# A gated attention and feed-forward stack on one core: first stage reordered, query and key weights folded into one product

## The chip, the cores and the metric

One core of one Trainium2 chip runs the whole kernel. The metric is device time in microseconds for one execution; lower is better. Engines are TensorE (PE), VectorE (DVE), ScalarE (ACT) and GpSimd (POOL); SyncE (SP) issues most of the DMAs.

## The reference, cut to what matters

Eight sequences of 256 tokens, 128 features. Four residual layers: causal single-head attention from normalised `x` against a context, a quantised feed-forward layer, 16-head attention, and a mixture of experts.

```python
x = x + tanh(g_xattn[0]) * L0_xattn(layernorm(x), ctx, ctx, WK, WQ, WV)   # changed part
x = x + tanh(g_ffn[0])   * L0_ffn(layernorm(x), ...)       # fake-quantised, global max of |x|
x = x + tanh(g_xattn[1]) * L1_xattn(layernorm(x), ctx, ctx, Wq, bq, Wk, bk, Wv, bv, We, be)
x = x + tanh(g_ffn[1])   * L1_ffn(layernorm(x), ...)       # top 2 of 8 experts

def L0_xattn(inputs_for_keys, inputs_for_values, inputs_for_queries, WK, WQ, WV):
    keys, values = inputs_for_keys @ WK, inputs_for_values @ WV
    queries = inputs_for_queries @ WQ
    scores = queries @ keys.T / sqrt(128)         # causal mask
    return softmax(scores) @ values
```

The first argument is the normalised `x`, so the keys come from `x` and the queries and values from the context. The values `v1` and keys `k1` of the third layer also come from the context alone, and the first stage computes them on the way.

## The kernel before, in words

Each engine has a program of its own, in a fixed order, and the programs meet through semaphores. Work runs in stages: A (the first attention), B (the feed-forward layer and the queries of the third layer), C (16-head attention with routing), D (experts). The change is in stage A.

Stage A is a software pipeline written as `step_a(s)` on each engine. `skewed` calls it for s = -1 to 1 written out, for s = 2 to 5 in a hardware loop of two steps a turn, and for s = 6 to 9 written out again. In step s an engine works on four batches: `m` = s+1 (inputs turned, projections), `s` (scores, softmax), `b` = s-1 (attention output into `x`, statistics) and `o` = s-2 (normalised rows `xn2` for stage B).

- TensorE, in this order: scores of s (`bank[4]`, from `qk0`), transposes of the probabilities of b, transposes of context and normalised rows of m (`bank[0]`, L1475 and L1477), attention of b, transposes of `xn2` of o (L1491), projections of m with `wq0` and `wk0` (`bank[1]`), value products of m for both attention layers (`bank[2]`, `wv0` and `wv1`), product with `wk1` (`bank[3]`). All products go through one helper, L1449.
- ScalarE: copies probabilities of b (L693), copies `cx_t` of m (L698), the two exponentials of s (L702, L704), copies `qk0` of m (L710), copies `v0` (L714), copies `xn2_t` of o (L717), makes `k_hi` of m (L723).
- VectorE: `first_rows` of batch s+2 (L952, normalised rows `xn1`), mask of s (L974), reciprocal of b, `xn2` of o (L926), row maxima of s (L988, L989), `amax` of o (L993), factor of b (L997), attention output of b into `x` (L1002), statistics of b (L933), in step 0 `weight_scales` (L913 to L921), copy of `v1` of m (L1012), variances of b (L941), `k_lo` of m (L1018).
- GpSimd: for each batch `rstd_of` (L497 adds eps, L500 raises to -0.5) once the variances are there, then the rounding of one chunk of feed-forward weights (L514, L517, L520). Ahead of that, at the start, four `rstd_of` for the four blocks of `x` and memsets of constants (L505 to L509). Behind it, `partition_all_reduce` (L544) for the global maximum with which stage B starts.
- SyncE loads the context of batch n once batch n-2 has been turned (`cx_turned`), with two zero fills of `sorted_rows` behind each load. After the last `k_lo` it issues the DMAs of `slot_keys` (L315). ScalarE's queue loads the five weights (L686).

At the start (step -1) VectorE waits for `x`, makes the statistics of block 0 (`first_norm`, L883 and L887), waits for its `rstd`, makes the rows of batch 0, then the statistics of the three other blocks, and the rows of batch 1. TensorE turns context and rows of batch 0 once both are there, and projects.

## Time and profile before

| | us |
|---|---|
| three timed runs, median (lowest to highest) | 395.38 (393.43 to 395.67) |
| the profiled execution, whole | 393.81 |
| its span, from first to last instruction | 392.1 |
| TensorE busy | 307.4 (78%) |
| VectorE busy | 261.1 (67%) |
| ScalarE busy | 202.0 (52%) |
| GpSimd busy | 161.4 (41%) |

The busy times are sums over the whole span, over stages with different limits. Times in the rows below are microseconds from the first instruction of the span, and come from the profiled execution, so they are to be set against its own 393.81 us.

### The profile page before, as it was taken

The page shows a single profiled execution, that of the slowest core. Times are in us where ns is not written, and L with a number is a line of the kernel's source. Part 1 is how long each engine was busy: PE and PEld are TensorE (multiplying, and loading weights), DVE is VectorE, ACT ScalarE, POOL GpSimd, SP SyncE. Part 2 cuts the span into 40 slices and gives each one's busy share as a digit, 9 for nine tenths or more (in the row PEclk, how much of TensorE's full clock was granted, in tenths as well). Part 3 has the DMA queues.
Part 4 walks back from the last instruction along what each step waited for, and adds up shares of the span by engine and source line. Part 5 has one row for each costly group of instructions (what it writes and reads, how often), then busy time and mean ns, then how long its engine had stood idle before and what let it go on. Part 6 is the DMA issues. An engine that isn't in the chain of part 4 may idle for free.

```text
span 392.1 us, 7394 instructions
## 1 busy us (share of the span) xinstructions
PE 307.4 (78%) x2316; PEld 248.3 (63%) x2317; DVE 261.1 (67%) x870; ACT 202.0 (52%) x411; POOL 161.4 (41%) x293
## 2 busy tenths in 40 slices
PE   1898972633577899999999999986698999999800
PEld 0787751103235678777877787763587999999800
DVE  4788885998865988787979797947275232223216
ACT  1465742739434667655665656565244453443504
POOL 4613351802627001407173634535627654544510
PEclk9999995655556999999999999999599999999965
DMA  7766725551100111102010101003745788777155
GB/s 200 273 244 235 273 37 72 85 114 18 30 10 2 40 23 27 36 17 54 22 49 22 50 22 48 9 22 101 215 140 180 227 244 256 220 231 240 36 169 172
DMA packets 30618, 43.76 MB, mean 112 GB/s; under 512 B 5075, under 2 KB 24086, under 8 KB 30198
## 3 DMA queue, kind: packets, MB, share of 16 engines
q1 hardware_dynamic: 25798, 35.71, 31.9%
q0 software_dynamic: 3008, 6.23, 5.1%
q10 hardware_dynamic: 1776, 1.38, 1.1%
q8 instruction: 18, 0.29, 0.3%
q14 instruction: 18, 0.15, 0.2%
HBM read 21.99 MB, written 15.01 MB: 94 GB/s over the span
## 4 chain that ended last, share of the span: by engine, by line
PE 41%; POOL 17%; issue 17%; DVE 13%; DMA 7%; ACT 3%; DVEq 1%; POOLq 0%; SPq 0%; ACTq 0%
PE bank L1449 37%; POOL y_rows L670 11%; DMA k_all<-k_hi 4%; DVE nmax L1191 2%; POOL k_all L315 2%; DMA y_in<-y_rows 2%; DVE xn L926 2%; POOL sorted_rows L617 2%; PE bank L1697 1%; PE bank L1709 1%; POOL x L558 1%; DMA x<-in_x 1%; POOL rstd L500 1%; DVE h L1105 1%; PE bank L1491 1%
## 5 line engine op out<-in xcount | busy, mean ns | idle before, releaser
L833 ACT ACTIVATE probs<-bank 128x512 f32<-128x512 f32 x128 | 71.0, 596 | 43.9 <-PE bank L1449 43.4
L1191 DVE TENSOR_REDUCE nmax<-bank 128x2 f32<-128x512 f32 x128 | 81.9, 680 | 5.3 <-PE bank L1449 4.6
L844 ACT ACTIVATE hid<-bank,wbuf 128x256 f32<-128x256 f32 x92 | 39.6, 474 | 50.8 <-PE bank L1449 50.8
L670 POOL DMA_INDIRECT y_rows<-yout,to_row x46 | 44.2, 960 | 40.2 <-DVE yout L1398 32.3
L1449 PE MATMUL bank<-q_st,k_quad 128*128 128x256 f32 x256 | 55.4, 306 | 0.8 <-ACT probs L833 0.7
L1449 PE MATMUL bank<-k_quad,q_st 128*128 128x256 f32 x256 | 53.7, 297 | 2.2 <-DVE nmax L1191 1.1
L1449 PE MATMUL bank<-xg_t,wbuf 128*128 128x256 f32 x184 | 45.7, 393 | 2.4 <-issue 1.8
L1449 PEld LDWEIGHTS bank<-q_st,k_quad 128*128 128x128 f32 x256 | 38.1, 190 | 11.9 <-ACT probs L833 11.2
L1449 PE MATMUL bank<-wbuf,hid 128*128 128x128 f32 x368 | 45.0, 275 | 0.5 <-DVE yout L1398 0.5
L1449 PEld LDWEIGHTS bank<-k_quad,q_st 128*128 128x128 f32 x256 | 40.7, 198 | 4.5 <-DVE nmax L1191 2.0
L1449 PEld LDWEIGHTS bank<-wbuf,hid 128*128 128x128 f32 x368 | 43.0, 192 | 0.8 <-DVE yout L1398 0.7
L1449 PEld LDWEIGHTS bank<-xg_t,wbuf 128*128 128x128 f32 x184 | 34.3, 196 | 7.1 <-issue 3.2
L617 POOL DMA_INDIRECT sorted_rows<-token_row,place x32 | 31.6, 987 | 14.9 <-issue 8.4
L497 POOL TENSOR_TENSOR var_eps<-mv,eps_row 128x2 f32<-128x2 f32 (+1 forms) x20 | 4.1, 205 | 76.1 <-DVE mv L941 73.3
L1449 PE MATMUL bank<-probs,v_st 128*32 128x256 f32 x512 | 34.3, 385 | 0.7 <-ACT probs L833 0.7
L1382 DVE COPY xg_t<-bank 128x256 f32<-128x256 f32 x23 | 9.8, 425 | 30.5 <-PE bank L1764 30.4
L1398 DVE TENSOR_TENSOR yout<-bank,wbuf 128x256 f32<-128x256 f32 x23 | 9.8, 424 | 20.3 <-PE bank L1449 20.3
L1449 PEld LDWEIGHTS bank<-probs,v_st 128*32 128x32 f32 x512 | 13.4, 109 | 10.6 <-ACT probs L833 1.0
L586 POOL TENSOR_TENSOR v_st<-v,bv 128x64 f32<-128x64 f32 x32 | 9.2, 322 | 23.5 <-PE bank L1449 23.3
L1449 PE MATMUL bank<-xq,wgu_t 128*128 128x512 bf16 (+1 forms) x23 | 10.3, 577 | 8.8 <-DVE xq L1058 6.2
L1211 DVE TENSOR_TENSOR q_st<-bank,q_st 128x512 fp32r<-128x512 f32 x16 | 11.0, 686 | 9.2 <-PE bank L1449 9.2
L1449 PE MATMUL bank<-wd_t,hq 128*128 128x128 bf16 (+1 forms) x48 | 5.8, 310 | 13.6 <-DVE hq L1111 13.6
(237 smaller groups left out, 588.7 us busy)
## 6 DMA issues: line engine op xcount, KB each, us to landing
wbuf<-in_moe_pack SPq DMA_DIRECT2D x23, 578.0 KB, 4.1
sorted_rows<-zeros SPq DMA_DIRECT2D x15, 572.0 KB, 4.2
k_quad<-k_all SPq DMA_DIRECT2D x64, 48.0 KB
xg<-sorted_rows SPq DMA_DIRECT2D x23, 132.0 KB, 3.5
ctx_in<-in_ctx SPq DMA_DIRECT2D x8, 128.0 KB, 2.7
x<-in_x SPq DMA_DIRECT2D x4, 256.0 KB, 4.7
k_all<-k_hi SPq DMA_DIRECT2D x16, 64.0 KB
k_all<-k_lo SPq DMA_DIRECT2D x16, 64.0 KB
```

Of the source, the lines that this page charges most:

```text
L315: eng.dma_start(k_all[32 * j + 8 * s:32 * j + 8 * s + 8, g, :].bitcast(F32), src[r0:r0 + 8, :].bitcast(F32)).then_inc(sem(f"k_slotted{s // ...
L586: pool.tensor_tensor(dst[:, :, :, 48 * r:48 * r + 8], heads(v1f[:, ds(s.n * SEQ + i * P, P)]), heads(bv1[:, :]), ALU.add)\
L617: pool.indirect_dma_start(out=sorted_rows[:, :], out_offset=bass.IndirectOffsetOnAxis(ap=place[:, c:c + 1], axis=0), in_=token_row[b % 3][ ...
L670: pool.indirect_dma_start(out=y_rows[:, :], out_offset=bass.IndirectOffsetOnAxis(ap=to_row[n % 4][:, i:i + 1], axis=0), in_=yout[n % 3][:, ...
L833: act.activation(probs[quad % 2][:, j, :, :], bank[2 + j % 2][:, :] .rearrange("p (r s) -> p r s", r=2), ACT.Exp, scale=SC1)\
L844: act.activation(hid[n % 2][:, ch, :], bank[ch][:, 0:SLOT], ACT.Gelu, bias=wbuf[n % WB][:, B1P + ch:B1P + ch + 1]).then_inc(sem("gelued"), 1)
L926: return dve.tensor_scalar(out, src, mv[par][:, i, 0:1], rstd[par][:, i:i + 1], ALU.subtract, ALU.mult)
L1191: dve.tensor_reduce(nmax[m.par][:, gp, qt, :, j], bank[QUERY_BANKS[u % 3]][:, :].rearrange("p (r s) -> p r s", r=2), AX.X, ALU.max, negate ...
L1211: dve.tensor_tensor(qs, bank[5][:, :].rearrange("p (g s) -> p g s", g=2), qs.bitcast(F32), ALU.add).then_inc(sem("q_shifted"), 1)
L1382: dve.tensor_copy(xg_t[n % 2][:, :], bank[6][:, 0:SLOT]).then_inc(sem("xg_t_ready"), 1)
L1398: dve.tensor_tensor(yout[n % 3][:, :].rearrange("p (i d) -> p i d", d=DM), bank[5][:, 0:SLOT].rearrange("p (i d) -> p i d", d=DM), wbuf[n ...
L1449: return pe.matmul(out, lhsT, rhs, start=start, stop=stop, **kw)
```

## The change

The product of query and key weights is formed once at the start (`wqk`), and the context is projected with it alone; the scores then take the normalised rows as turned (`cx_t`). Normalised rows of batches 2 to 7 are made by GpSimd. ScalarE copies `v1`. `k_lo` of batch s is made in step s instead of s-1. `first_norm` of blocks 2 and 3 moves to step 0 and `weight_scales` to step 1. At the start TensorE runs warm-up products on constants, turns the context as soon as it has landed, and makes the value products ahead of the transposes of the rows. Semaphores of `x` and `y` loads are shared (`block_landed`).

```diff
-        qk0 = [sb(f"qk0_{i}", [P, 512], scope=a) for i in range(2)]
+        w0_t = sb("w0_t", [P, 2 * DM], scope=a)
+        wqk = sb("wqk", [P, DM], scope=a)
+        q0 = [sb(f"q0_{i}", [P, SEQ], scope=a) for i in range(2)]
...
# GpSimd
-            for k in range(TILES // BT):
+            def first_rstd(k):
                 rstd_of(LN1 + k + 1, mv1[:, BT * k:BT * k + BT, :], var_eps[k % 2], rstd1[:, BT * k:BT * k + BT], BT)
+            def first_rows(n):
+                pool.wait_ge(sem("cx_turned"), n - 1)
+                pool.wait_ge(sem("rstd_done"), LN1 + n // 2 + 1)
+                for i in range(2):
+                    j = 2 * n + i
+                    ins = pool.tensor_scalar(xn1[n % 2][:, i, :], x[:, j * P:(j + 1) * P], mv1[:, j, 0:1],
+                                             rstd1[:, j:j + 1], ALU.subtract, ALU.mult)
+                ins.then_inc(sem("xn1_ready"), 1)
+            first_rstd(0)
...
+            for k in range(1, TILES // BT):
+                first_rstd(k)
+                if k == 1:
+                    first_rows(2)
...
             for b in range(BATCH):
+                if b + 3 < BATCH:
+                    first_rows(b + 3)
                 rstd_of(LN2 + b + 1, mv[b % 2], var_eps[b % 2], rstd[b % 2], 2)
...
# ScalarE
+            def first_a():
+                act.wait_ge(sem("first_turned"), 1)
+                act.activation(cx_t[0][:, 0:256], bank[0][:, 0:256], ACT.Copy).then_inc(sem("first_copied"), 1)
+                act.wait_ge(sem("first_turned"), 2)
+                act.activation(w0_t[:, :], bank[7][:, 0:2 * DM], ACT.Copy).then_inc(sem("first_copied"), 1)
+                act.wait_ge(sem("first_turned"), 3)
+                act.activation(wqk[:, :], bank[7][:, 2 * DM:3 * DM], ACT.Copy).then_inc(sem("first_copied"), 1)
+                act.wait_ge(sem("v_projected"), 1)
+                act.activation(v0[0][:, :], bank[2][:, 0:256], ACT.Copy).then_inc(sem("v0_ready"), 1)
+                act.wait_ge(sem("cx_turned"), 1)
+                act.activation(cx_t[0][:, 256:512], bank[0][:, 256:512], ACT.Copy).then_inc(sem("cx_ready"), 1)
+                act.activation(v1[:, 0:2, :].rearrange("p i n -> p (i n)"), bank[2][:, 256:512], ACT.Copy)\
+                   .then_inc(sem("v1_ready"), 1)
+                act.wait_ge(sem("k1_projected"), 1)
+                act.wait_ge(sem("cols_set"), 1)
+                act.activation(k_hi[:, 0:SEQ], bank[3][:, 0:256], ACT.Identity,
+                               bias=cols[:, BKC:BKC + 1]).then_inc(sem("k_hi_done"), 1)
...
-                    act.activation(qk0[m.par][:, :], bank[1][:, :], ACT.Copy).then_inc(sem("qk0_ready"), 1)
+                    act.activation(q0[m.par][:, :], bank[1][:, 0:256], ACT.Copy).then_inc(sem("q0_ready"), 1)
...
                     act.activation(v0[m.par][:, :], bank[2][:, 0:256], ACT.Copy).then_inc(sem("v0_ready"), 1)
+                    act.activation(v1[:, :, :].rearrange("p i n -> p (i n)")[:, ds(m.n * SEQ, SEQ)],
+                                   bank[2][:, 256:512], ACT.Copy).then_inc(sem("v1_ready"), 1)
...
# VectorE
                     first_rows(0, 0)
-                    for k in range(1, 4):
-                        first_norm(k)
+                    first_rows(1, 1)
                     dve.wait_ge(sem("cols_turned"), 1)
                     dve.tensor_copy(cols[:, :], bank[6][:, 0:64]).then_inc(sem("cols_set"), 1)
-                    first_rows(1, 1)
-                elif (s + 2).valid:
-
-                    dve.wait_ge(sem("rstd_done"), LN1 + 4)
-                    wait(dve, sem("cx_turned"), s.n + 1)
-                    first_rows((s + 2).n, s.par)
+                    first_norm(1)
...
+                    dve.wait_ge(sem("k_hi_done"), s.n + 1)
+                    dve.scalar_tensor_tensor(k_lo[:, ds(s.n * SEQ, SEQ)], bank[3][:, 0:256], cols[:, BKC:BKC + 1],
+                                             k_hi[:, ds(s.n * SEQ, SEQ)].bitcast(F32), ALU.add, ALU.subtract)\
+                       .then_inc(sem("k_split"), 2)
...
                 if is_step(s, 0):
+                    first_norm(2)
+                    first_norm(3)
+                if is_step(s, 1):
                     weight_scales()
-                if m.valid:
-                    dve.wait_ge(sem("v0_ready"), m.n + 1)
-                    dve.tensor_copy(v1[:, :, :].rearrange("p i n -> p (i n)")[:, ds(m.n * SEQ, SEQ)],
-                                    bank[2][:, 256:512]).then_inc(sem("v1_ready"), 1)
...
# TensorE
+            def warm_up(n):
+                ones_zeros = ident[:, :].bitcast(BF16)
+                for _ in range(n):
+                    mm(bank[4][:, 0:2 * P], ones_zeros[:, 0:P], ones_zeros)
+            def first_products():
+                warm_up(7)
+                ct = cx_t[0][:, 0:256]
+                pe.wait_ge(sem("ctx_landed0"), 16)
+                for i in range(2):
+                    ins = pe.transpose(bank[0][:, P * i:P * i + P], ctx_in[0][:, i, :], ident[:, :])
+                ins.then_inc(sem("first_turned"), 1)
+                warm_up(7)
+                pe.wait_ge(sem("wqk_landed"), 32)
+                for i, w in enumerate((wq0, wk0)):
+                    ins = pe.transpose(bank[7][:, P * i:P * i + P], w[:, :], ident[:, :])
+                ins.then_inc(sem("first_turned"), 1)
+                warm_up(2)
+                pe.wait_ge(sem("first_copied"), 2)
+                mm(bank[7][:, 2 * P:3 * P], w0_t[:, 0:P], w0_t[:, P:2 * P]).then_inc(sem("first_turned"), 1)
+                pe.wait_ge(sem("wa_landed"), 48)
+                pe.wait_ge(sem("first_copied"), 1)
+                for i in range(2):
+                    mm(bank[2][:, P * i:P * i + P], ct[:, P * i:P * i + P], wv0[:, :])
+                for i in range(2):
+                    ins = mm(bank[2][:, 256 + P * i:256 + P * i + P], ct[:, P * i:P * i + P], wv1[:, :])
+                ins.then_inc(sem("v_projected"), 1)
+                pe.wait_ge(sem("rows_landed"), 32)
+                pe.transpose(bank[6][:, 0:64], rows[:, :], ident[0:64, 0:64]).then_inc(sem("cols_turned"), 1)
+                pe.wait_ge(sem("xn1_ready"), 1)
+                for i in range(2):
+                    ins = pe.transpose(bank[0][:, 256 + P * i:256 + P * i + P], xn1[0][:, i, :], ident[:, :])
+                ins.then_inc(sem("cx_turned"), 1)
+                pe.wait_ge(sem("first_copied"), 3)
+                mm(bank[1][:, 0:256], wqk[:, :], ct).then_inc(sem("q0_projected"), 1)
+                mm(bank[3][:, 0:256], wk1[:, :], ct).then_inc(sem("k1_projected"), 1)
+                pe.wait_ge(sem("cx_ready"), 1)
...
-                    mm(bank[4][:, 0:128], qk0[s.par][:, 0:128], qk0[s.par][:, 256:384])
-                    mm(bank[4][:, 128:384], qk0[s.par][:, 128:256], qk0[s.par][:, 256:512])\
+                    mm(bank[4][:, 0:128], q0[s.par][:, 0:128], xt[:, 0:128])
+                    mm(bank[4][:, 128:384], q0[s.par][:, 128:256], xt)\
...
-                    mm(bank[1][:, 0:256], wq0[:, :], ct)
-                    mm(bank[1][:, 256:512], wk0[:, :], xt).then_inc(sem("qk0_projected"), 1)
+                    mm(bank[1][:, 0:256], wqk[:, :], ct).then_inc(sem("q0_projected"), 1)
```

## Rows read from the trace of the kernel before

**Rows 1.** Busy time of each engine in one inner step: stretch, length, then engines.

```profile
core 0: us, PE busy (x) PEld busy (x) DVE busy (x) ACT busy (x) POOL busy (x), PEclk, DMA share, GB/s
31.07:36.74 5.67, 4.98 (x33) 4.30 (x33) 4.68 (x20) 3.52 (x12) 1.88 (x6) 1.00 0.60 231
```

**Rows 2.** Waits, 25.49 to 53: total us, times, longest.

```profile
DVE v L1012 <- ACT v L714: 2.7, 5, 0.6
```

**Rows 3.** Chain of waits, end of the first stage: start, us, what.

```profile
56.81 0.16 DVE mv L941
...
57.04 0.20 POOL var_eps L497
...
57.31 0.71 POOL rstd L500
58.05 0.61 DVE xn L926 x2
...
61.86 0.61 DVE xn L926 x2
```

**Rows 4.** Timeline of VectorE, steps 6 and 7: start, us, what.

```profile
48.68 0.67 DVE L926 TENSOR_SCALAR xn<-x,mv,rstd 128x128 f32<-128x128 f32 x2
...
52.75 0.48 DVE L1018 SCALAR_TENSOR_TENSOR k_lo<-bank,cols,k_hi 128x256 fp32r<-128x256 f32 x1
53.15 0.55 DVE L974 SCALAR_TENSOR_TENSOR scores<-bank,causal 128x384 f32<-128x384 f32 x1
...
53.73 0.79 DVE L926 TENSOR_SCALAR xn<-x,mv,rstd 128x128 f32<-128x128 f32 x2
...
55.54 0.61 DVE L1002 SCALAR_TENSOR_TENSOR x<-bank,rinv,x 128x128 f32<-128x128 f32 x2
```

**Rows 5.** Timeline of all engines and queues, start to step 2.

```profile
0.81 0.44 SPq L344 DMA_DIRECT2D ctx_in<-in_ctx  x1
...
2.85 0.45 ACTq L686 DMA_DIRECT2D wk<-in_L_xattn_Wk  x1
...
7.48 0.60 DVE L952 TENSOR_SCALAR xn<-x,mv_first,rstd_first 128x128 f32<-128x128 f32 x2 [1.45 <-POOL rstd_first L500]
7.99 0.87 DVE L883 BATCH_NORM_STATS2 stats<-x 128x6 f32<-128x128 f32 x4
...
8.22 0.66 PE L1475 MATMUL bank<-ident,ctx_in 128*128 128x128 f32 x2 [8.22 <-DVE xn L952]
...
8.89 0.38 DVE L887 BATCH_NORM_AGGREGATE mv_first<-stats 128x2 f32<-128x6 f32 x4
...
14.49 0.83 PE L1449 MATMUL bank<-qk 128*128 128x128 f32 x4
...
17.38 0.94 DVE L913 TENSOR_REDUCE w_amax<-wq_in 128x6 f32<-128x768 f32 x1
...
19.11 0.24 DVE L921 TENSOR_SCALAR sd_row<-ident,w_scale 128x128 f32<-128x128 f32 x1
...
20.62 0.55 DVE L974 SCALAR_TENSOR_TENSOR scores<-bank,causal 128x384 f32<-128x384 f32 x1
...
26.31 0.62 DVE L926 TENSOR_SCALAR xn<-x,mv,rstd 128x128 f32 x2
```

**Rows 6.** Groups by form of TensorE, 8 to 14.4, then 26 to 53.

```profile
L1449 PE MATMUL bank<-cx_t,wk 128*128 128x256 f32 x4 | 2.1, 624 | 0.0
...
L1449 PE MATMUL bank<-cx_t,wq 128*128 128x256 f32 x10 | 3.0, 380 | 0.0
```

**Rows 7.** Groups by form of GpSimd, 0 to 104: busy us, mean ns, idle before.

```profile
L514 POOL TENSOR_SCALAR w_tmp<-wq_in,w_inv 128x128 f32<-128x128 f32 x6 | 2.3, 375 | 0.0
...
L544 POOL PARTITION_ALL_REDUCE amax<-amax x1 | 0.4, 377 | 5.8 <-issue 5.8
```

**Rows 8.** Groups by form of ScalarE, 15 to 64.

```profile
L704 ACT ACTIVATE probs<-scores,nmax 128x256 f32<-128x256 f32 x8 | 3.9, 493 | 0.0
...
L714 ACT ACTIVATE v<-bank 128x256 f32<-128x256 f32 x7 | 2.7, 381 | 1.5 <-PE bank L1449 1.5
```

**Rows 9.** From issue to landing: the context (one tile), a weight (DMA view).

```profile
DMA to landing us min/median/max: 2.2/2.7/3.8
...
wk<-in_L_xattn_Wk ACTq DMA_DIRECT2D x1, 64.0 KB, 3.9
```

More of the change, by code:

```diff
@@ L694, in step_a @@
                        .then_inc(sem("probs0_t_ready"), 1)
-                if m.valid:
+                if is_step(s, -1):
+                    first_a()
+                elif m.valid:
                     act.wait_ge(sem("cx_turned"), m.n + 1)
                     wait(act, sem("k1_projected"), m.n - 1)
+                    wait(act, sem("scored"), m.n - 1)
                     act.activation(cx_t[m.par][:, :], bank[0][:, :], ACT.Copy).then_inc(sem("cx_ready"), 1)
@@ L707, in step_a @@
                 if m.valid:
-                    act.wait_ge(sem("qk0_projected"), m.n + 1)
+                    act.wait_ge(sem("q0_projected"), m.n + 1)
                     wait(act, sem("scored"), m.n - 1)
-                    act.activation(qk0[m.par][:, :], bank[1][:, :], ACT.Copy).then_inc(sem("qk0_ready"), 1)
-                if m.valid:
+                    act.activation(q0[m.par][:, :], bank[1][:, 0:256], ACT.Copy).then_inc(sem("q0_ready"), 1)
+                if m.valid and not is_step(s, -1):
                     act.wait_ge(sem("v_projected"), m.n + 1)
@@ L718, in step_a @@
                        .then_inc(sem("xn2_t_ready"), 1)
-                if m.valid:
-                    if isinstance(s.it, int) and s.n == -1:
-                        act.wait_ge(sem("cols_set"), 1)
+                if m.valid and not is_step(s, -1):
                     act.wait_ge(sem("k1_projected"), m.n + 1)
@@ L861, in scale_sums @@
             def scale_sums(k):
-                act.wait_ge(sem(f"y_landed{k}"), 16)
+                act.wait_ge(sem(f"block_landed{k}"), 32)
                 for j in range(2):
@@ L1412, in add_sums @@
             def add_sums(n, k):
-                dve.wait_ge(sem(f"y_landed{k}"), 16)
+                dve.wait_ge(sem(f"block_landed{k}"), 32)
                 for j in range(2):
@@ L1469, in step_a @@
                     ins.then_inc(sem("probs0_turned"), 1)
+                if start:
+                    first_products()
+                    return
                 if m.valid:
@@ L1493, in step_a @@
                 if m.valid:
-                    if start:
-                        pe.wait_ge(sem("rows_landed"), 32)
-                        pe.transpose(bank[6][:, 0:64], rows[:, :], ident[0:64, 0:64]).then_inc(sem("cols_turned"), 1)
-                        pe.wait_ge(sem("wa_landed"), 80)
                     pe.wait_ge(sem("cx_ready"), m.n + 1)
-                    wait(pe, sem("qk0_ready"), m.n)
-                    mm(bank[1][:, 0:256], wq0[:, :], ct)
-                    mm(bank[1][:, 256:512], wk0[:, :], xt).then_inc(sem("qk0_projected"), 1)
+                    wait(pe, sem("q0_ready"), m.n)
+                    mm(bank[1][:, 0:256], wqk[:, :], ct).then_inc(sem("q0_projected"), 1)
                 if m.valid:
```

22 lines of the change are left out of this document (8 added, 14 removed).

## The prediction

> **What bounds the kernel now.** I read the busy time of each engine in one step of the first stage, then who waited for whom in that stage, then the chain of waits over its end, then VectorE's own timeline of one step, and at last the start, instruction by instruction. The first stage runs batch by batch: step s scores batch s, attends batch s-1 and normalises batch s-2 for the next stage. In the step from 31.07 to 36.74 us TensorE is busy 4.98 of 5.67 us, VectorE 4.68 and ScalarE 3.52 [rows 1]: no engine is full, so a ring of hand-offs sets the step. The waits name one of them: VectorE's copy of the values waits 0.5 to 0.6 us in each of five steps for ScalarE's copy of its half of the same bank [rows 2]. The chain over the end of the stage shows the ring that stays when that is gone: VectorE ends the variances of batch 6 at 56.97, GpSimd adds eps and takes the power (57.04 to 58.02), VectorE starts that batch's normalised rows (`xn2`) at 58.05 [rows 3]. That answer of GpSimd's costs VectorE 1.08 us. In the inner steps it lies today beside `first_rows` and k_lo, which VectorE runs in that time.
>
> So `xn2` of batch n is my anchor. It starts at 26.31 for batch 0 [rows 5], at 53.73 for batch 5 [rows 4] and at 58.05 for batch 6 [rows 3]. What follows it there (batch 7, then the feed-forward stage) is a line of dependent work, and I let a shift of the anchor pass to the end.
>
> **The change, part by part.**
>
> *Folded weights.* One projection of 256 columns goes from each step. A projection is two instructions; ten instructions took 3.0 us at the fast level, 0.6 a projection [rows 6], and neighbours overlap in part. TensorE has some 0.7 us a step idle already [rows 1], so this alone gives between 0 and 0.45 us a step; I take it as cover for the rest and give it no term. The copy of the projections on ScalarE shrinks from 512 to 256 columns.
>
> *Copies of the values on ScalarE.* 256 columns take 0.38 us there [rows 8]. With the shorter projection copy ScalarE's 3.52 us become about 3.7 in a step of 4.8 or more, so it is hidden. Queued behind it are the copy of `xn2` and k_hi, which nobody needs before the next step. VectorE loses its copy and the 0.5 us wait ahead of it.
>
> *Normalised rows on GpSimd.* VectorE loses two instructions (0.60 us [rows 5]). GpSimd gains two a batch. Its nearest row is L514, 128x128 with one column as operand, at 0.375 us [rows 7]; I take 0.4, or 0.8 a batch. Behind them is queued `rstd` of the next batch. GpSimd has 1.88 us of work in a step of 5.67 [rows 1], and after an `rstd` VectorE does not hand it the next variances for about 3.7 us, of which weight rounding takes 1.2. There is room for 2.5 us of rows.
>
> *k_lo a step later.* Same instruction, 0.40 us from its start to that of the next [rows 4], now between the row maxima and `amax`. TensorE's product for k1 of the next batch now waits for it, but has scores, transposes, attention and value products ahead of it; hidden.
>
> *The new step.* In step 7 of the trace VectorE has neither rows nor value copy: `xn2` at 53.73 with maxima and `amax` behind it, the attention output at 55.54, variances to 56.97, and the next `xn2` at 58.05 [rows 3, 4]. That is the ring, 4.32 us; k_lo adds 0.40. I take 4.8 us a step, with 0.08 for GpSimd's extra work. Another ring is shorter: scores on TensorE (0.83 [rows 5]), mask, `xn2` and maxima on VectorE (from 53.15 to before the attention output at 55.54, without `amax`: an estimated 2), two exponentials on ScalarE, the wider 0.49 [rows 4, 8], and the copy of the projection (0.4), about 4.1 to 4.3. From batch 0 to batch 6 the anchor takes 31.74 us now and 6 x 4.8 = 28.8 after: 2.9 us gained. From below the step has 4.3 (another 3 us); from above 5.05, what batch 4 to 5 took with the value copy and its wait still in (48.68 to 53.73 [rows 4]), which leaves 1.4.
>
> *The start.* Today the normalised rows start at 7.48, TensorE's first transposes at 8.22, and scores of batch 0 at 14.49 [rows 5]. Four projection instructions took 2.1 us there against 1.2 later (four tenths of 3.0 [rows 6]): these durations are those of TensorE's 1.2 GHz level, while the record of the clock says 1.00 for all of that time. After, the context is transposed when it has landed, between 3.0 and 4.6 us (issued at 0.81, landing 2.2 to 3.8 [rows 9]); I take 4.0. Two transposes 0.7, seven warm-up products an estimated 1.5, two transposes of weights 0.5, ScalarE's copy 0.4, the weight product 0.5: 7.6 us. The last weight landed by 6.8 (issued at 2.85, 3.9 later [rows 9]) and is no wait. Then the value products, as many columns as two projections: 1.2 us at the fast level, 2.1 at the slow. The rows of batch 0, ready at 8.1 as now, wait for TensorE: their transposes end at 9.3 or 10.3. Products for q0 and k1, again 1.2 or 2.1, then k_hi and q0 copies on ScalarE one after the other, about 0.8: scores at 11.3 or 13.2. TensorE worked some 6 us before it ran fast today; after, the warm-ups start at about 2.3, so I take 11.5, near the fast end. That is 3.0 us earlier.
>
> Then VectorE's own list counts: mask of batch 0 at 12.4, maxima and k_lo to 14.0, and the norms of blocks 2 and 3, moved here out of the start, at 1.2 each (four statistics from 7.99, 0.87, plus 0.38 [rows 5]): mask of batch 1 at 16.5, against 20.62. Step 1 then has the weight scales (17.38 to 19.3, 1.9 us [rows 5]), moved from step 0: 3.3 us of other work, 1.9, and GpSimd's 1.08 put `xn2` of batch 0 at 22.8, against 26.31: 3.5 us gained. At the slow level throughout, 1.7 less.
>
> *Rest.* The first reduction on GpSimd comes after 5.8 us idle [rows 7], begun when its last `rstd` ended. A loading step that starts when GpSimd reaches it moves with it. The Trainium skill, GPSIMD Engine Reference, says that the first call of a freshly loaded kernel pays about 6 us; by that too the wait would move with the stage, and no run here shows its cause. The slotting of keys by DMA starts with the last k_lo, so it moves with the stage too.
>
> *Sum.* 3.5 + 2.9 = 6.4 us. The profiled execution took 393.81 us (span 392.1 and 1.7 around it), so it would be 387.4. The three timed runs (393.43, 395.38, 395.67) and this one have a mean of 394.6; from that I forecast 388.2.
>
> **A rule against the change.** VectorE's pair of `xn2` instructions took 0.79 us at 53.73 with GpSimd's weight rounding beside it, and 0.60 at 58.05 without [rows 3, 4]; so work on GpSimd can cost VectorE 0.19 us. The Trainium skill, SBUF — State Buffer, in "Who interferes with whom", has one port pair shared by the two as an exclusive lock, held for the whole instruction, so that the loser blocks; by it the moved rows would be paid by VectorE in full where they meet its fast forms. The trace agrees that they meet and shows half such a block.
>
> **Rivals.** (a) *The moved rows still cost VectorE their time*, 2 x 0.375 in each of six steps, 4.5 us back: 392.7. For: the 0.19 us above. Against: the rows fall beside k_lo, `amax` and the attention output, not beside `xn2`. (b) *The start stays slow*: warm-up products hold the queue and the level does not rise in time; gain 4.7, time 389.9. (c) *GpSimd becomes the bound, and the kernel is slower*: it takes `rstd` of a batch only after the rows of a later one. A power on four columns takes it about a microsecond, so an instruction of two column operands may cost far more than 0.375. Its room is 2.5 us; beyond that each microsecond of rows costs 6. The gain of 6.4 is gone at 3.6 us a batch, 1.8 an instruction; at 2.2 an instruction the time is 388.2 + 6 x 1.9 = 399.6. Only L514 speaks against it. (d) *The gain stops at the feed-forward stage*, because GpSimd's first reduction starts at 67.66 whatever came before (a load of fixed end): 394.6. The idle time of 5.8 us without releaser is for it, that it begins with GpSimd's arrival against.
>
> **How the numbers follow.** Forecast with its own spread 0.60, (a) 0.10, (b) 0.17, (c) 0.05, (d) 0.08. A measurement here tells about 1% (4 us) from no change. Faster by over 1% means under 390.6: most of the forecast and of (b), 0.70. Within 1%: (a), (d), the tail of the forecast, 0.25. Slower: 0.05, all (c). The range takes the early end of a ring of 4.4 us a step with a fast start, 385.2, and reaches (a) on the other side: 385.2 to 392.9.
>
> **What would show it.** Right: `xn2` starts some 4.8 us apart, each 1.1 us behind its variances, with GpSimd's power in between; scores of batch 0 near 11.5; the last `xn2` near 55.5 instead of 61.86 [rows 3]; GpSimd's first reduction 5.8 us behind its last `rstd`; everything after shifted alike. Wrong: `xn2` over 5.2 us apart; GpSimd's rows over 1 us each; products at the start at 0.6 us as now; the first reduction still at 67.7.

## The result and the profile after

| | before | after |
|---|---|---|
| median of the timed runs (20 each, same chips), us | 395.42 | 393.03 |
| lowest to highest, us | 393.43 to 397.95 | 391.15 to 395.29 |
| ratio to before, 95% interval | | 0.994 (0.9921 to 0.9959) |
| the profiled execution (span), us | 393.81 (392.1) | 392.89 (391.1) |
| start of `xn2` of batch 0 and of batch 7, us | 26.31, 61.86 | 26.64, 59.20 |

The kernel became faster by 0.6%, 2.4 us by the medians; I had forecast 6.4. In the table of experiments below, the ratios leave out slow executions, those over 1.5% above the fastest of the same kernel (four of e2's twelve, one of e9's six), while the medians are of all. The anchor of the prediction tells where the difference lies: the loop of the first stage gained what was forecast, the start gained nothing.

The timeline of the kernel after, all engines, from TensorE's value products and GpSimd's constants to GpSimd's first reduction (start us, us, engine, line, operation, count, idle time before it and what ended that):

```profile
6.91 1.06 PE L1484 MATMUL bank<-wv,cx_t 128*128 128x128 f32 x8
...
7.40 0.30 POOL L519 MEMSET we_pad<- 128x256 f32 x1
7.45 3.62 DVE L995 TENSOR_SCALAR xn<-x,mv_first,rstd_first 128x128 f32<-128x128 f32 x4 [1.45 <-POOL rstd_first L502]
7.65 0.52 POOL L521 MEMSET sel_qhi<- 128x512 f32 x1
...
8.11 0.51 POOL L521 MEMSET sel_qlo<- 128x512 f32 x1
8.58 1.83 POOL L523 MEMSET neg_max_pad<- 128x1024 f32 x2
...
10.62 0.44 PE L1522 MATMUL bank<-ident,xn 128*128 128x128 f32 x2 [2.45 <-DVE xn L995]
...
12.85 1.62 PE L1484 MATMUL bank<-cx_t,q 128*128 128x128 f32 x4 [0.93 <-ACT q L753]
...
14.62 0.56 DVE L1011 SCALAR_TENSOR_TENSOR scores<-bank,causal 128x384 f32<-128x384 f32 x1 [2.22 <-PE bank L1484]
...
17.02 1.91 PE L1484 MATMUL bank<-wv,cx_t 128*128 128x128 f32 x8
...
20.39 0.56 DVE L1011 SCALAR_TENSOR_TENSOR scores<-bank,causal 128x384 f32<-128x384 f32 x1 [1.81 <-PE bank L1484]
...
26.64 0.67 DVE L969 TENSOR_SCALAR xn<-x,mv,rstd 128x128 f32 x2 [0.72 <-POOL rstd L502]
...
27.61 1.57 POOL L514 TENSOR_SCALAR xn<-x,mv_first,rstd_first 128x128 f32<-128x128 f32 x2
...
65.32 0.38 POOL L565 PARTITION_ALL_REDUCE amax<-amax  x1 [6.16 <-issue]
```

See the row at 7.45. The four instructions that make the rows of batches 0 and 1 start as before (7.48 [rows 5]), but take 3.62 us. The first two, the rows of batch 0, end at 10.56, 0.15 us behind GpSimd's five memsets (8.58 + 1.83 = 10.41). Before, these memsets ran behind all four `rstd_of` of the start. Now they stand behind the first alone, beside these rows. TensorE, which had run at its fast level (eight value products in 1.06 us), waits 2.45 us for the rows, and its scores of batch 0 take 1.62 us where they took 0.83 [rows 5]. The view by stretches shows the granted clock beside it (length, busy time of each engine with its count, granted clock, DMA):

```profile
core 0: us, PE busy (x) PEld busy (x) DVE busy (x) ACT busy (x) POOL busy (x), PEclk, DMA share, GB/s
...
8.00:10.60 2.60, 0.17 (x1) 0.03 (x1) 2.60 (x3) 0.38 (x1) 2.41 (x4) 1.00 0.85 195
10.60:12.80 2.20, 1.30 (x6) 0.85 (x6) 1.76 (x11) 1.50 (x6) 0.24 (x2) 0.93 0.47 146
12.80:16.00 3.20, 2.47 (x8) 1.81 (x8) 1.35 (x4) 0.73 (x4) 2.58 (x3) 0.50 0.85 349
16.00:20.00 4.00, 3.99 (x16) 3.67 (x17) 2.51 (x17) 2.22 (x8) 2.35 (x4) 0.58 0.82 326
...
31.53:36.34 4.81, 4.50 (x33) 3.87 (x33) 4.00 (x18) 3.53 (x12) 3.66 (x8) 1.00 0.69 271
...
273.40:391.00 117.60, 92.90 (x612) 84.38 (x611) 41.69 (x176) 46.08 (x111) 54.39 (x60) 0.88 0.64 190
```

TensorE is busy 0.17 of 2.60 us behind 8.00, and from 12.8 to 20 us the granted clock is 0.50 to 0.58, its 1.2 GHz level. So step 0 runs with value products at 1.91 us instead of 1.06, and mask of batch 1 waits for TensorE until 20.39. The inner step is the one of the forecast: 4.81 us against 5.67 [rows 1], VectorE busy 4.00 instead of 4.68, GpSimd 3.66 instead of 1.88. The last row is the last stage; I come back to it below.

The waits from 26 to 53 us (total us, times, longest):

```profile
DVE xn L969 <- POOL rstd L502: 2.8, 6, 0.7
```

And the chain of waits over the end of the stage:

```profile
57.89 0.16 DVE mv L984
...
58.12 0.29 POOL var_eps L499
...
58.47 0.70 POOL rstd L502
...
59.20 0.61 DVE xn L969 x2
```

The wait for ScalarE's value copy [rows 2] is gone, and `xn2` itself now waits for GpSimd's power, as forecast; the same hand-off of 1.1 us as in [rows 3] ends the stage.

### The profile page after: what moved, and what is told of

It reads as the page before. It is cut to its first block, busy times and chain, and to the rows that moved or that the text cites. A ratio compares the mean times of both kernels' runs of the same rounds, so it can differ in the third digit from the quotient of the medians.

```text
span 391.1 us, 7392 instructions
## 1 busy us (share of the span) xinstructions
PE 310.8 (79%) x2321; PEld 249.7 (64%) x2321; DVE 258.0 (66%) x850; ACT 203.2 (52%) x422; POOL 171.6 (44%) x305
## 4 chain that ended last, share of the span: by engine, by line
PE 39%; issue 18%; DVE 18%; POOL 17%; DMA 3%; ACT 3%; POOLq 0%; DVEq 0%; SPq 0%; ACTq 0%
PE bank L1484 35%; POOL y_rows L691 11%; DVE nmax L1226 2%; DMA y_in<-y_rows 2%; POOL sorted_rows L638 2%; POOL rstd L502 2%; DVE xn L969 2%; DVE h L1111 1%; DVE amax L1099 1%; PE bank L1770 1%; POOL x L579 1%; PE bank L1782 1%; DMA x<-in_x 1%; DVE xn L995 1%; DVE x L1043 1%
## 5 line engine op out<-in xcount | busy, mean ns | idle before, releaser
L1484 PE MATMUL bank<-xg_t,wbuf 128*128 128x256 f32 x184 | 47.5, 404 | 2.4 <-issue 1.8
L1484 PEld LDWEIGHTS bank<-xg_t,wbuf 128*128 128x128 f32 x184 | 35.3, 203 | 7.7 <-issue 3.3
L1484 PEld LDWEIGHTS bank<-probs,v_st 128*32 128x32 f32 x512 | 13.4, 109 | 10.6 <-ACT probs L876 1.0
```

Source lines behind the costliest of these rows:

```text
L1484: return pe.matmul(out, lhsT, rhs, start=start, stop=stop, **kw)
```

## The experiments

Each kernel was timed against the kernel before on its own chip. "First" and "last" are the starts of `xn2` of batches 0 and 7; "step" is the mean of the four steps from batch 1 to batch 5. These three come from one execution of each kernel, the profiled one.

| | first | step | last | median / before, us | ratio (95%) |
|---|---|---|---|---|---|
| before | 26.31 | 5.48 | 61.86 | | |
| after | 26.64 | 4.74 | 59.20 | 393.03 / 395.42 | 0.994 (0.9921 to 0.9959) |
| e1 | 23.90 | 4.69 | 57.15 | 391.43 / 395.05 | 0.991 (0.9877 to 0.9942) |
| e2 | 28.54 | 4.72 | 61.81 | 393.3 / 395.05 | 0.9911 (0.9873 to 0.9949) |
| e3 | 29.22 | 5.51 | 64.90 | 396.87 / 395.05 | 1.0043 (1.0013 to 1.0072) |
| e4 | 22.91 | 4.74 | 55.35 | 389.07 / 395.05 | 0.9873 (0.9821 to 0.9925) |
| e5 | 22.21 | 4.74 | 54.77 | 388.53 / 396.38 | 0.9814 (0.9769 to 0.9859) |
| e6 | 22.67 | 4.84 | 55.37 | 389.74 / 396.38 | 0.9857 (0.9814 to 0.99) |
| e7 | 22.27 | 4.96 | 56.74 | 391.11 / 396.38 | 0.9874 (0.9829 to 0.9919) |
| e8 | 27.05 | 4.74 | 59.60 | 391.44 / 396.38 | 0.989 (0.9841 to 0.9939) |
| e9 | 22.54 | 4.85 | 55.57 | 388.92 / 395.05 | 0.9816 (0.9777 to 0.9856) |
| e10 | 23.43 | 4.96 | 58.11 | 390.82 / 395.05 | 0.9899 (0.9867 to 0.9931) |
| e12 | 23.34 | 5.00 | 58.14 | 390.28 / 395.05 | 0.9882 (0.9848 to 0.9915) |
| e13 | 22.25 | 4.55 | 53.19 | 385.64 / 395.05 | 0.9755 (0.971 to 0.98) |

### Are the memsets what holds the start?

**e1: the five memsets moved out of the start**, behind the rows of batch 3; the rest is the kernel after.

```diff
             first_rstd(0)
-            pool.memset(we_pad[:, :, :], 0.0).then_inc(sem("consts_set"), 1)
-            for n in ("qhi", "qlo"):
-                pool.memset(sel[n][:, :, :].bitcast(F32), 0.0).then_inc(sem("p_const"), 1)
-            for i in range(2):
-                pool.memset(neg_max_pad[i][:, :, :, :, :].bitcast(F32), 0.0).then_inc(sem("p_const"), 1)
...
                 if b + 3 < BATCH:
                     first_rows(b + 3)
+                if b == 0:
+                    pool.memset(we_pad[:, :, :], 0.0).then_inc(sem("consts_set"), 1)
+                    for n in ("qhi", "qlo"):
+                        pool.memset(sel[n][:, :, :].bitcast(F32), 0.0).then_inc(sem("p_const"), 1)
+                    for i in range(2):
+                        pool.memset(neg_max_pad[i][:, :, :, :, :].bitcast(F32), 0.0).then_inc(sem("p_const"), 1)
```

> The changed kernel, with GpSimd's five memsets (we_pad, sel, neg_max_pad) moved from behind its first rstd to behind the rows of batch 3. Theory L (the memsets keep VectorE's normalised rows of batches 0 and 1 from running: 3.62 us for four instructions in the changed kernel): the four take 1.2 us, end by 8.7 instead of 11.07, TensorE turns the rows of batch 0 near 8.1 instead of 10.62, its idle stretch of 2.5 us is gone and it keeps the durations of the fast level, so scores of batch 0 near 10.5 instead of 12.85 and in 0.83 instead of 1.62 us; xn2 of batch 0 near 23 instead of 26.64; ratio to the kernel before 0.983 to 0.986. Rival (the four instructions are slow for another reason, such as a DMA into x beside them): they still take over 3 us and the ratio stays at 0.994.

The timeline of e1:

```profile
7.41 1.11 DVE L996 TENSOR_SCALAR xn<-x,mv_first,rstd_first 128x128 f32<-128x128 f32 x4 [1.45 <-POOL rstd_first L502]
...
19.59 0.51 DVE L959 TENSOR_REDUCE w_amax<-wd_in 128x1 f32<-128x352 f32 x1
...
19.77 0.53 POOL L554 MEMSET sel_qlo<- 128x512 f32 x1
...
20.14 1.97 DVE L962 TENSOR_SCALAR w_scale<-w_amax 128x7 f32<-128x7 f32 x1
...
20.23 1.85 POOL L556 MEMSET neg_max_pad<- 128x1024 f32 x2
...
24.63 0.44 PE L1571 MATMUL bank<-ident,xn 128*128 128x128 f32 x2 [2.79 <-DVE xn L970]
...
25.71 1.91 PE L1485 MATMUL bank<-wv,cx_t 128*128 128x128 f32 x8
```

The rows take 1.11 us instead of 3.62, and the first anchor comes 2.74 us earlier than after the change. But the time fell less than expected (0.991 against 0.983 to 0.986): the memsets now stand beside `weight_scales`, and there they do the same thing again. The `tensor_scalar` that makes `w_scale`, seven columns wide, takes 1.97 us, and ends with the memsets at 22.1. TensorE then waits 2.79 us for `xn2`, and falls to the slow level: the step from 23.90 to 29.72 takes 5.82 us. The `tensor_reduce` at 19.59, beside the same memsets, takes 0.51 us as it does without them.

**e3: the counter-test, in the kernel before.** Its five memsets are moved to behind its first `rstd_of`, where the change has them; nothing else is touched.

```diff
             for k in range(TILES // BT):
                 rstd_of(LN1 + k + 1, mv1[:, BT * k:BT * k + BT, :], var_eps[k % 2], rstd1[:, BT * k:BT * k + BT], BT)
-            pool.memset(we_pad[:, :, :], 0.0).then_inc(sem("consts_set"), 1)
-            for n in ("qhi", "qlo"):
-                pool.memset(sel[n][:, :, :].bitcast(F32), 0.0).then_inc(sem("p_const"), 1)
-            for i in range(2):
-                pool.memset(neg_max_pad[i][:, :, :, :, :].bitcast(F32), 0.0).then_inc(sem("p_const"), 1)
+                if k == 0:
+                    pool.memset(we_pad[:, :, :], 0.0).then_inc(sem("consts_set"), 1)
+                    for n in ("qhi", "qlo"):
+                        pool.memset(sel[n][:, :, :].bitcast(F32), 0.0).then_inc(sem("p_const"), 1)
+                    for i in range(2):
+                        pool.memset(neg_max_pad[i][:, :, :, :, :].bitcast(F32), 0.0).then_inc(sem("p_const"), 1)
```

> The kernel before, with nothing changed but the place of GpSimd's five memsets: behind its first rstd, as in the changed kernel. Theory L: VectorE's first pair of rows (0.60 us) ends near 10.5 instead of 8.08, the whole start moves by 2.4 us, ratio 1.006 to 1.007. Rival: GpSimd is idle there and the rows still take 0.60 us, ratio 1.000 or a little under.

```profile
7.54 0.30 POOL L506 MEMSET we_pad<- 128x256 f32 x1
7.59 3.11 DVE L953 TENSOR_SCALAR xn<-x,mv_first,rstd_first 128x128 f32<-128x128 f32 x2 [1.45 <-POOL rstd_first L500]
...
10.85 0.66 PE L1476 MATMUL bank<-ident,ctx_in 128*128 128x128 f32 x2 [10.85 <-DVE xn L953]
```

That is the timeline of e3. The two instructions that took 0.60 us [rows 5] take 3.11, and TensorE's first transposes move from 8.22 to 10.85. The last anchor is 3.04 us later and the median 1.8, a ratio a little under the expected 1.006. So this one placement, by itself, makes the kernel before slower.

**e4: one memset stays.** As e1, but the memset of `we_pad` (0.30 us) stays behind the first `rstd_of`.

```diff
             first_rstd(0)
             pool.memset(we_pad[:, :, :], 0.0).then_inc(sem("consts_set"), 1)
-            for n in ("qhi", "qlo"):
-                pool.memset(sel[n][:, :, :].bitcast(F32), 0.0).then_inc(sem("p_const"), 1)
-            for i in range(2):
-                pool.memset(neg_max_pad[i][:, :, :, :, :].bitcast(F32), 0.0).then_inc(sem("p_const"), 1)
```

The four taken away here stand where e1 has them.

> The changed kernel with one memset (we_pad, 0.30 us) left behind the first rstd and the four others moved as in e1. If the loss goes by what stands in the queue: the four rows of VectorE take 1.2 us plus about 0.3, TensorE turns the rows near 8.3, within 0.4 us of e1. If the meeting as such costs a fixed stall: nearly the 2.4 us of the changed kernel.

The timeline of e4:

```profile
7.37 0.30 POOL L519 MEMSET we_pad<- 128x256 f32 x1
7.43 1.11 DVE L996 TENSOR_SCALAR xn<-x,mv_first,rstd_first 128x128 f32<-128x128 f32 x4 [1.45 <-POOL rstd_first L502]
...
19.42 1.71 DVE L962 TENSOR_SCALAR w_scale<-w_amax 128x7 f32<-128x7 f32 x1
```

One short memset beside the rows costs them nothing that the trace shows: 1.11 us either way. The queue of memsets behind it is what costs. `w_scale` is still held, 1.71 us. TensorE then idles 2.52 us, but here it kept its level, so that the next step takes 4.89 us instead of 5.82. The first anchor, at 22.91, is 1.0 us earlier than in e1, and most of that has nothing to do with memsets: scores of batch 0 are already 0.72 us earlier (10.32 against 11.04), since TensorE reached its fast durations at 5.4 us instead of about 8, before the memset at 7.37. This moment differs from one profiled execution to the next with the same start code (scores of batch 0 at 11.16 in e5 below, at 10.30 in e6), so a difference under 1 us in the first anchor says little.

**e5: the memsets where VectorE has no fast instruction.** Four of them go ahead of the first `rstd_of`, where GpSimd waits for statistics anyway, and the fifth behind the rows of batch 2, beside VectorE's statistics.

```diff
-            first_rstd(0)
             pool.memset(we_pad[:, :, :], 0.0).then_inc(sem("consts_set"), 1)
             for n in ("qhi", "qlo"):
                 pool.memset(sel[n][:, :, :].bitcast(F32), 0.0).then_inc(sem("p_const"), 1)
-            for i in range(2):
-                pool.memset(neg_max_pad[i][:, :, :, :, :].bitcast(F32), 0.0).then_inc(sem("p_const"), 1)
+            pool.memset(neg_max_pad[0][:, :, :, :, :].bitcast(F32), 0.0).then_inc(sem("p_const"), 1)
+            first_rstd(0)
...
                 if k == 1:
                     first_rows(2)
+                    pool.memset(neg_max_pad[1][:, :, :, :, :].bitcast(F32), 0.0).then_inc(sem("p_const"), 1)
```

> The changed kernel, with four of the five memsets ahead of GpSimd's first rstd, in the 2.5 us in which it waits for the first variances, and the fifth behind its rows of batch 2. There VectorE runs no tensor_scalar beside them. Theory: the rows of VectorE take 1.1 us, w_scale on 128x7 takes 0.17 instead of the 1.97 and 1.71 us of e1 and e4, TensorE's idle stretch in step 1 shortens from 2.8 (e1) and 2.5 (e4) to about 1 us and it stays at the fast level; xn2 of batch 0 near 21.2, the last xn2 near 53.7; ratio 0.978 to 0.983. Rival (w_scale waits for its weights, not for GpSimd): it stays at 1.7 us and the time is that of e4.

The timeline of e5:

```profile
7.35 1.12 DVE L995 TENSOR_SCALAR xn<-x,mv_first,rstd_first 128x128 f32<-128x128 f32 x4 [1.45 <-POOL rstd_first L502]
...
11.16 0.89 PE L1484 MATMUL bank<-cx_t,q 128*128 128x128 f32 x4 [0.93 <-ACT q L753]
...
16.07 0.53 DVE L1011 SCALAR_TENSOR_TENSOR scores<-bank,causal 128x384 f32<-128x384 f32 x1
...
20.25 0.17 DVE L961 TENSOR_SCALAR w_scale<-w_amax 128x7 f32<-128x7 f32 x1
...
22.21 0.67 DVE L969 TENSOR_SCALAR xn<-x,mv,rstd 128x128 f32 x2 [0.72 <-POOL rstd L502]
...
54.77 0.60 DVE L969 TENSOR_SCALAR xn<-x,mv,rstd 128x128 f32<-128x128 f32 x2 [0.32 <-POOL rstd L502]
```

With no memset beside a `tensor_scalar` of VectorE, scores of batch 0 start at 11.16 (forecast: 11.5), mask of batch 1 at 16.07 (16.5), `xn2` of batch 0 at 22.21 (22.8) and of batch 7 at 54.77 (55.5). My expectation for e5 itself, 21.2 and 53.7, was 1 us too early. The change with its memsets here is 1.9% faster than before, three times the gain of the change as made. e5 is the base of all that follows.

### What are the warm-up products worth?

**e8: e5 without them.**

```diff
-                for _ in range(n):
+                for _ in range(0):
                     mm(bank[4][:, 0:2 * P], ones_zeros[:, 0:P], ones_zeros)
```

> e5 without the sixteen warm-up products. If they bring TensorE to the fast level early: the value products at the start take 1.9 instead of 1.1 us, q0 and k1 2.1 instead of 1.2, scores of batch 0 1.5 to 2 us later, loss 1.5 to 3 us. Rival: TensorE stays slow for other reasons, or VectorE's list hides it; loss under 0.5 us.

The timeline of e8:

```profile
6.97 2.08 PE L1484 MATMUL bank<-wv,cx_t 128*128 128x128 f32 x8 [0.57 <-DMA wk<-in_L_xattn_Wk]
...
20.81 0.56 DVE L1011 SCALAR_TENSOR_TENSOR scores<-bank,causal 128x384 f32<-128x384 f32 x1 [2.49 <-PE bank L1484]
```

All of step 0 runs at the durations of the slow level, and the first anchor is 4.84 us later than in e5. The profiled executions, 393.75 and 388.77 us, differ by as much (4.98), but that of e8 lies 2.3 above its median, and the medians differ by 2.9 us only. So the warm-ups are worth some 3 to 5 us; six executions of each don't say it nearer.

**e2: e1 without warm-ups** asked the same of another base.

> As e1, without the sixteen warm-up products. If the warm-ups bring TensorE to its fast level early: without them the value products take 1.9 us instead of 1.06, scores of batch 0 come 1.5 to 2 us later than in e1, and the whole is 1.5 to 2 us slower than e1. Rival (the warm-ups only fill the queue): the same start or an earlier one, the same time.

Its first anchor is 4.64 us later than e1's (28.54 against 23.90), as in e8. But its interval holds e1's ratio, so the times don't tell the two apart, and I rest nothing on it.

### Which part makes the shorter step?

**e6: the rows of batches 2 to 7 back on VectorE**, where the kernel before has them, in e5.

```diff
-                if b + 3 < BATCH:
-                    first_rows(b + 3)
...
+                elif (s + 2).valid:
+                    dve.wait_ge(sem("rstd_done"), LN1 + (2 if is_step(s, 0) or is_step(s, 1) else 4))
+                    wait(dve, sem("cx_turned"), s.n + 1)
+                    first_rows((s + 2).n, s.par)
```

> e5 with the rows of batches 2 to 7 back on VectorE, at the head of the step as in the kernel before. If the ring variances, GpSimd's rstd, xn2 sets the step, 0.60 us of rows go into VectorE's idle time of 0.3 to 0.7 a step: xn2 spaced by 4.8 to 5.0, loss against e5 0 to 1.5 us in all. If moving the rows is what shortened the step: 5.3 us or more a step, loss over 3 us.

**e7: the copy of `v1` back on VectorE**, in e5.

```diff
-                    act.activation(v1[:, :, :].rearrange("p i n -> p (i n)")[:, ds(m.n * SEQ, SEQ)],
-                                   bank[2][:, 256:512], ACT.Copy).then_inc(sem("v1_ready"), 1)
...
+                if m.valid and not start:
+                    dve.wait_ge(sem("v0_ready"), m.n + 1)
+                    dve.tensor_copy(v1[:, :, :].rearrange("p i n -> p (i n)")[:, ds(m.n * SEQ, SEQ)],
+                                    bank[2][:, 256:512]).then_inc(sem("v1_ready"), 1)
                 if b.valid:
                     variances_of(b.n + (LN2 + 1), b.par, 2)
```

> e5 with the copy of v1 of batches 1 to 7 back on VectorE, behind the statistics, waiting for ScalarE's v0. If that copy and its wait are what the old ring held: xn2 spaced by 5.3 to 5.6 us, 0.5 to 0.8 a step more than e5, loss 3 to 4.5 us over six steps. If VectorE's idle time takes it too: under 1 us in all.

**e10: both back**, the edits of e6 and e7 together.

> e5 with both the rows (e6) and the copy of v1 (e7) back on VectorE. Each alone cost little (xn2 spaced by 4.84 and 4.96 against 4.74). If they share one idle time on VectorE, the wait for rstd (0.3 to 0.6 us a step): the two together are 5.2 to 5.5 us a step, loss 3 to 5 us. If each costs only its own 0.1 to 0.2: 5.05 a step, loss 2 us.

**e12: both back, and `k_lo` as well**, one step earlier behind the variances as before. What is left of the change in the loop is the folded product with its shorter copy.

```diff
-                    dve.wait_ge(sem("k_hi_done"), s.n + 1)
-                    dve.scalar_tensor_tensor(k_lo[:, ds(s.n * SEQ, SEQ)], bank[3][:, 0:256], cols[:, BKC:BKC + 1],
-                                             k_hi[:, ds(s.n * SEQ, SEQ)].bitcast(F32), ALU.add, ALU.subtract)\
-                       .then_inc(sem("k_split"), 2)
...
                     variances_of(b.n + (LN2 + 1), b.par, 2)
+                if m.valid:
+                    dve.wait_ge(sem("k_hi_done"), m.n + 1)
+                    dve.scalar_tensor_tensor(k_lo[:, ds(m.n * SEQ, SEQ)], bank[3][:, 0:256], cols[:, BKC:BKC + 1],
+                                             k_hi[:, ds(m.n * SEQ, SEQ)].bitcast(F32), ALU.add, ALU.subtract)\
+                       .then_inc(sem("k_split"), 2)
```

> e5 with rows, copy of v1 and k_lo all back where they were: what is left of the change is the folded product, the new start and the moved norms and weight scales. If the fold gives nothing: 5.6 to 5.7 us a step as in the kernel before. If it gives 0.4: 5.2 to 5.3.

Against e5's step of 4.74 us, rows on VectorE cost 0.10, the value copy 0.22, both 0.22, and with `k_lo` 0.26. They don't add up, since each only uses slack that the others leave. e10 and e12 both came out below everything that I had expected of them (5.05 and 5.2), and e7 between its two cases. Against 5.48 before, e12 has 5.00: with the fold and its shorter copy alone, these four steps keep two thirds of their gain (0.48 of 0.74). The view by stretches of e12:

```profile
23.34:30.03 6.69, 5.92 (x30) 5.22 (x31) 4.77 (x22) 3.47 (x10) 2.33 (x8) 0.74 0.39 157
30.03:50.02 19.99, 17.28 (x118) 14.61 (x117) 18.31 (x78) 12.67 (x39) 6.84 (x19) 1.00 0.59 226
```

In the second row, the four steps, VectorE is busy 18.31 of 19.99 us, 92%: it is the bound, with the same work as before. And its wait for ScalarE's value copy, 2.7 us in five waits before [rows 2], doesn't occur once from 30 to 53 us in e12. The likely reason, which no run separates, is that the shorter projection and its shorter copy bring ScalarE to the values earlier. So the wait that I had named as the ring to break is broken by the fold already, without moving the copy. Only in the slow step ahead of these four is it back, once, with 1.27 us.

The first row shows what the column "step" leaves out. The step from batch 0 to batch 1 takes 6.69 us in e12, at a granted clock of 0.74, against 4.89 in e5 at 1.00. Over the whole loop, from the first to the last anchor, e12 takes 34.80 us, 35.55 before and 32.56 in e5: there the parts put back are worth 2.24 us of 2.99. In e7 it is the same with the value copy alone, as its view shows:

```profile
22.27:28.20 5.93, 5.21 (x25) 4.58 (x25) 4.48 (x19) 2.72 (x9) 3.31 (x8) 0.71 0.45 177
```

Its loss over the loop is 1.91 us, and its median is 2.6 us above that of e5. e10 has the same slow step (6.28 us at 0.73), e6 and e9 have not. Whether a later `xn2` made TensorE fall back in these three, or whether it might have happened to the others too, one profiled execution of each doesn't show.

**e9: the fold's TensorE time given back**: e5 with one more product of 256 columns in each step, into the free half of the bank, whose result nobody reads.

```diff
+                    mm(bank[1][:, 256:512], wk0[:, :], ct)
                     mm(bank[1][:, 0:256], wqk[:, :], ct).then_inc(sem("q0_projected"), 1)
```

> e5 with one more product of 256 columns ahead of q0 in steps 0 to 6 (its result goes unused): the TensorE work that the fold took away, nothing else. If TensorE has idle time (0.6 to 0.9 us a step in e5) and another ring sets the step, as I predicted: xn2 spaced by 4.7 to 4.9 as in e5, loss under 1 us. If the fold is what shortened the step: 0.35 to 0.45 us a step more, loss 2 to 3 us.

The waits of e9 from 26 to 46 us:

```profile
DVE scores L1011 <- PE bank L1484: 2.2, 4, 0.8
...
DVE xn L969 <- POOL rstd L502: 0.2, 1, 0.2
```

The step grows from 4.74 to 4.85 only. The wait moves from GpSimd's power (1.8 us in that stretch in e5) to TensorE's scores. So TensorE's saved time, with the other parts in place, is worth 0.1 us a step. Seen from this side the moves carry nearly all of the gain (0.63 of 0.74), seen from e12 the fold carries most of it. The two overlap, and neither share belongs to one part alone.

### Can the new ring be shortened?

**e13: e5 with `k_lo` between the reciprocal and `xn2`**, in the gap in which VectorE waits for GpSimd's power.

```diff
+                if s.valid:
+                    dve.wait_ge(sem("k_hi_done"), s.n + 1)
+                    dve.scalar_tensor_tensor(k_lo[:, ds(s.n * SEQ, SEQ)], bank[3][:, 0:256], cols[:, BKC:BKC + 1],
+                                             k_hi[:, ds(s.n * SEQ, SEQ)].bitcast(F32), ALU.add, ALU.subtract)\
+                       .then_inc(sem("k_split"), 2)
                 if o.valid:
...
-                    dve.wait_ge(sem("k_hi_done"), s.n + 1)
-                    dve.scalar_tensor_tensor(k_lo[:, ds(s.n * SEQ, SEQ)], bank[3][:, 0:256], cols[:, BKC:BKC + 1],
-                                             k_hi[:, ds(s.n * SEQ, SEQ)].bitcast(F32), ALU.add, ALU.subtract)\
-                       .then_inc(sem("k_split"), 2)
```

> e5 with k_lo between the reciprocal and xn2 instead of behind the row maxima, so that it runs while VectorE waits for GpSimd's rstd. If that ring sets the step: the wait of 0.28 to 0.55 us ahead of xn2 shrinks to nearly nothing, xn2 spaced by 4.4 to 4.5 instead of 4.74, gain of 1.5 to 2.4 us, ratio 0.974 to 0.978. If the ring through scores and exponentials (4.1 to 4.3 by my estimate) is longer than I put it: 4.7 again, no gain.

The timeline of VectorE in e13:

```profile
30.44 0.56 DVE L1011 SCALAR_TENSOR_TENSOR scores<-bank,causal 128x384 f32<-128x384 f32 x1 [0.52 <-PE bank L1485]
...
30.99 0.46 DVE L1018 SCALAR_TENSOR_TENSOR k_lo<-bank,cols,k_hi 128x256 f32 x1
31.37 0.59 DVE L969 TENSOR_SCALAR xn<-x,mv,rstd 128x128 f32 x2
```

`xn2` no longer waits, the step is 4.55 us, and mask waits 0.3 to 0.5 us for TensorE's scores instead. At 385.64 us and a ratio of 0.9755 it is faster than both kernels, with intervals apart from both; from e5 its interval (0.971 to 0.98 against 0.9769 to 0.9859) is not apart, so against e5 the evidence is the step. It confirms that the hand-off to GpSimd was what set the step of 4.74.

## Why the prediction was wrong

**The start** is the step that failed. I wrote that "the rows of batch 0, ready at 8.1 as now, wait for TensorE". They were ready at 10.6, 2.5 us later, and TensorE waited for them. The term of 3.5 us was -0.33. Along the list: scores of batch 0 at 12.85 against 11.5 (1.35 late), mask of batch 0 at 14.62 against 12.4 (2.2 late), mask of batch 1 at 20.39 against 16.5 (3.9 late), `xn2` of batch 0 at 26.64 against 22.8 (3.84 late). The first delay is the memsets' own; the others go with the slow level that followed TensorE's idle time. e3 shows the first link alone, e5 that both go when the memsets are moved; with a ratio of 0.9814 e5 is where the forecast had put the change (388.2 / 394.6 = 0.984). That the idle time caused the fall is likely but not shown, since e4 has one as long without a fall.

I followed the instructions that the change moved on TensorE, ScalarE and VectorE, and of GpSimd's the rows, but not its memsets, since they compute nothing that anyone there waits for. I had even weighed the mechanism. The row shows `tensor_scalar` held by memsets, four instructions in 3.62 us instead of 1.11. The Trainium skill, SBUF — State Buffer, "Who interferes with whom", has the pair that such an instruction takes in its fast form shared with GpSimd, held by whoever issues first while the other blocks, and `tensor_reduce` outside of it. This case's trace agrees that the two collide and that the reduction doesn't (1.97 us against 0.17 for `w_scale`, 0.51 beside memsets and without for the reduction). It differs in how long: by the page the lock lasts for one instruction, at most one memset of 0.95 us, and the measured block lasts until the chain of memsets ends, while a single memset of 0.30 us blocks nothing visible (e4). The measurement decides. I asked of that rule only what the moved rows would cost, and did not go through GpSimd's queue for what else now stood beside a fast form.

**The level of TensorE.** "At the slow level throughout, 1.7 less" was my price of a slow start. With the slow level e8 lost 4.84 us at the first anchor: its scores of batch 0 come 1.4 us later than in e5 (12.60 against 11.16), its mask of batch 1 4.7 us later (20.81 against 16.07), since in step 0 transposes, value products, projections and scores all stand ahead of that mask. Rival (b) had the slow start, for another reason (warm-ups that don't help, while e8 shows that they do), and too cheap.

**The loop** came out as forecast in sum: 31.74 to 28.75 us from batch 0 to batch 6, 2.99 us against 2.9, 4.79 a step against 4.8, with `xn2` 1.1 us behind its variances. Its parts were not so separate as I had them. I gave the fold no term and called it cover; with the moves in place it is worth 0.1 us a step (e9), but by itself it gives 0.48 of the 0.74 (e12), so it alone breaks the ring that I wanted to break by the moves.

**GpSimd's rows** took 0.79 us an instruction, not 0.4: 0.375 was an instruction with one column as operand [rows 7], this one has two. That is 1.57 a batch in a room of 2.5: e6, with these rows back on VectorE, has no shorter step, and rival (c) fell as the sum had it. **Rival (a)**, that these rows cost VectorE their time, fell with e6: putting them back on VectorE made the step longer, not shorter.

**Rival (d)**, a first reduction of fixed start, fell: it starts at 65.32 after 6.16 us of idle time, and in e5 at 60.45 after 5.72, so it is counted from GpSimd's arrival. The Trainium skill, GPSIMD Engine Reference, "Instruction dispatch", has the first call of a freshly loaded kernel pay about 6 us more, and the idle time in the trace agrees.

**The rest** was to pass the shift on. The last `xn2` is 2.66 us earlier and the medians differ by 2.4. For e5 the two are 7.09 and 7.85, for e13 8.67 and 9.41. In the two profiled executions themselves only 1.0 us of span is left. The last stage took 117.6 us after (last row of the view by stretches above); the same view of the kernel before has for it:

```profile
276.00:392.00 116.00, 91.02 (x612) 83.17 (x611) 41.67 (x176) 46.23 (x111) 54.40 (x60) 0.90 0.65 193
```

After, the same 612 matmuls are busy 1.9 us longer at a granted clock of 0.88 instead of 0.90. In the fourteen profiled executions the time behind the last `xn2` lies anywhere from 329.8 (e10) to 333.7 us (e13), without order by when the stage ended; before has 330.2 and after 331.9. So this difference is within what single executions show, and the medians, 2.4 us apart, are the better measure of the change.

**The range** had one slip: its lower end of 385.2 is the forecast less 3.0, which goes with a step of 4.3 us, not the 4.4 that I named. It changes nothing in the outcome.

## What to carry to other kernels

When a change moves work between engines, go through the queue of every engine it touches, fills of constants too, and ask of each instruction what VectorE does beside it: a chain of GpSimd's memsets beside a `tensor_scalar` holds VectorE until the chain ends. Put such fills beside statistics, reductions or waits. Where a stage starts up, price a stall of TensorE by what follows it at the slow level as well, not by its own length. And when several parts of a change each relieve the same ring, test from both sides, all back but one and one back alone: here each side gave the larger share to another part. Look at the first and the last step as well, since a mean over the middle steps leaves them out.

## What the runs showed of the hardware

- A single memset of 0.30 us beside four `tensor_scalar` cost them nothing visible (1.11 us with and without); five in a row stretched the same four to 3.62 us. A narrow instruction is held as well: 128x7 took 1.97 us in e1, against 0.17 in e5.
- GpSimd's `tensor_scalar` on 128x128 took 0.79 us with two columns as operands and 0.375 with one.
- After 2.45 us of idle TensorE (after) and 2.79 us (e1) the granted clock went to 0.50. After 2.52 us in e4 it stayed at 1.00. In e12 it was 0.74 over the step that begins at 23.34, behind an idle time of 1.55 us, while e6 had 1.56 us of idle time and stayed at 1.00. So the length of the last idle time alone doesn't decide it; what does, these runs leave open.
- In e8 the granted clock is 1.00 in every stretch from 2 to 24 us, while its eight value products at 6.97 take 2.08 us, against 1.06 in the kernel after. There the durations tell the level, and the record doesn't.
- With the same warm-ups and the same code up to there, products reached their fast durations at 5.6 us in e6 and at about 8 us in e5. What sets that moment, these runs leave open.
